# Gated attention and a mixture of experts: the residual addition on two other engines, and another order of the first products

**Profiler page.** One profiled execution on the slowest core, in us unless ns is written; L12 is line 12 of the kernel. 1 busy time (PEld: TensorE's weight loads), 2 busy tenths in 40 slices (PEclk: granted clock), 3 DMA queues, 4 the chain that ended last, 5 costly groups with the idle time before them and its releaser, 6 DMA issues.

```text
span 460.7 us, 11325 instructions
## 1 busy us (share of the span) xinstructions
PE 434.7 (94%) x4376; PEld 357.3 (78%) x4376; DVE 301.2 (65%) x565; ACT 216.1 (47%) x375; POOL 208.9 (45%) x228
## 2 busy tenths in 40 slices
PE   2877999999999999999999999999999999999996
PEld 1755677677776666777888988889888898888986
DVE  7967689999998884367664645546445454454545
ACT  4564578877877884753523223232232322322321
POOL 6663778876877353596371060150240460550000
PEclk9997599999999999999999999999999999999999
DMA  9623021020120300030001010010010000000022
GB/s 222 217 69 141 4 71 46 29 73 31 44 72 22 101 25 2 2 137 2 1 1 68 1 63 6 1 68 1 0 68 0 0 0 0 1 1 0 1 91 93
DMA packets 18452, 20.48 MB, mean 44 GB/s; under 512 B 5096, under 2 KB 17128, under 8 KB 18408
## 3 DMA queue, kind: packets, MB, share of 16 engines
q1 hardware_dynamic: 15912, 19.45, 12.7%
q10 hardware_dynamic: 2496, 0.41, 0.5%
HBM read 11.30 MB, written 2.10 MB: 29 GB/s over the span
## 4 chain that ended last, share of the span: by engine, by line
PE 77%; DVE 15%; issue 5%; DMA 1%; ACT 1%; SPq 0%; POOL 0%; DVEq 0%; ACTq 0%; POOLq 0%
PE PS L1298 64%; DVE MX L1005 6%; PE PS L1426 4%; PE PS L1384 3%; DVE SM L997 2%; PE PS L1410 2%; DVE SM L1000 1%; DVE X L1029 1%; DVE ST L1036 1%; PE PS L1443 1%; PE PS L1325 1%; DMA QK<-Q 1%; DMA X<-in_x 1%; PE PS L1287 1%; DVE ST L907 1%
## 5 line engine op out<-in xcount | busy, mean ns | idle before, releaser
L1190 DVE TENSOR_TENSOR SM<-SM,PS 128x512 f32<-128x512 f32 x64 | 43.8, 687 | 106.0 <-PE PS L1298 62.5
L845 ACT ACTIVATE SM<-PS 128x512 f32<-128x512 f32 x64 | 38.1, 599 | 138.4 <-PE PS L1298 138.4
L1298 PE MATMUL PS<-H2H,WH 128*128 128x512 f32 x256 | 100.5, 393 | 0.0
L1298 PE MATMUL PS<-H2L,WH 128*128 128x512 f32 x256 | 100.0, 391 | 0.0
L1298 PE MATMUL PS<-H2H,WL 128*128 128x512 f32 x256 | 99.8, 390 | 0.0
L1005 DVE TENSOR_REDUCE MX<-PS 128x8 f16<-128x1024 f32 x64 | 77.7, 1214 | 15.0 <-PE PS L1384 14.9
L694 ACT ACTIVATE E<-PS 128x1024 f32<-128x1024 f32 x64 | 65.4, 1022 | 25.3 <-PE PS L1410 24.0
L1298 PE MATMUL PS<-WL,MH 128*128 128x256 f32 x256 | 71.6, 280 | 0.0
L1298 PE MATMUL PS<-WH,MH 128*128 128x256 f32 x256 | 71.6, 280 | 0.0
L1298 PE MATMUL PS<-WH,ML 128*128 128x256 f32 x256 | 71.4, 279 | 0.0
L453 POOL TENSOR_SCALAR WH<-WS 128x512 fp32r<-128x512 f32 x18 | 26.8, 1491 | 70.3 <-PE PS L1298 69.7
(11 more groups left out here) (170 smaller groups left out, 689.2 us busy)
## 6 DMA issues: line engine op xcount, KB each, us to landing
WS<-in_Wexp SPq DMA_DIRECT2D x8, 768.0 KB, 4.4
QK<-Q SPq DMA_DIRECT2D x24, 128.0 KB, 2.1
QK<-K SPq DMA_DIRECT2D x21, 128.0 KB, 2.1
out<-X SPq DMA_DIRECT2D x8, 256.0 KB, 2.2
X<-in_x SPq DMA_DIRECT2D x3, 512.0 KB, 6.1
CTX<-in_ctxT SPq DMA_DIRECT2D x1, 768.0 KB, 6.5
X<-in_x SPq DMA_DIRECT2D x2, 256.0 KB, 4.0
QK<-MT SPq DMA_DIRECT2D x32, 4.0 KB
```

What stands on the lines that cost most here:

```text
L845: nc.scalar.activation(SIL[:, c, :], PS[:, c, :], ACT.Silu).then_inc(silu_done, 1)
L1190: nc.vector.tensor_tensor(MID[:, c, :], SIL[:, c, :], PS[:, 2 + c, :], ALU.mult).then_inc(m_done, 1)
L1298: last = mm(dst, s, m, start=n == 0, stop=n == len(ops) - 1)
```

**Timings so far.**

| what | value |
|---|---|
| median of 3 runs | 463.13 us (460.33 to 463.58) |
| profiled execution, its own time | 462.54 us |
| span of its profile | 460.7 us |
| mean granted TensorE clock | 0.981 |
| busy: TensorE | 434.7 us (94%) |
| busy: VectorE | 301.2 us (65%) |
| busy: ScalarE | 216.1 us (47%) |
| busy: GpSimd | 208.9 us (45%) |

**Computes.**

```python
# x (16, 128, 256), ctx (16, 128, 128), pos (16, 128, 2), 32 heads of 8
h = layernorm(x)
q, k, v = h @ Wq, *split(ctx @ Wkv, 2)          # q and k are turned by an axial rotation from pos
w = softmax(einsum('bqhd,bkhd->bhqk', q, k) / sqrt(8))
x = x + tanh(g_xattn) * (einsum('bhqk,bkhd->bqhd', w, v).reshape(...) @ Wout + bout)
h2 = layernorm(x)
wt = router_weights(h2, Wr, temperature)        # (16, 128, 8)
# 8 experts, F = 256, the first two with low-rank additions to their weights
out = sum_e wt[..., e] * ((silu(h2 @ Wg[e]) * (h2 @ Wu[e])) @ Wd[e])
x = x + tanh(g_ffn) * out
```

**Change tried.** Five things are changed.

1. The residual addition (one VectorE instruction from PSUM) becomes a scaled copy from PSUM to `YS` on ScalarE (`gated`) and an addition on GpSimd (`residual`). TensorE's waits for the free PSUM bank are now on the copy.
2. VectorE also rotates the first keys and computes their low part, which GpSimd did; the statistics of the first normalisation are split differently (parts 2, 2, 4, 8) and stand between the row maxima; the low half of the third hidden pair and its terms move forward.
3. TensorE computes 54 products of a constant tile ahead of the first transposes and 10 behind them.
4. The tables' products of pairs 4 to 7 come one place earlier.
5. The clearing of buffers is shared out anew, the first keys are spread by SyncE instead of ScalarE, and ScalarE's first operations are reordered.

```diff
-    PARTS = [slice(0, 2), slice(2, 4), slice(4, 6), slice(6, 16)]
+    PARTS = [slice(0, 2), slice(2, 4), slice(4, 8), slice(8, 16)]
...
+            def residual(b):                                   # GpSimd
+                pool.wait_ge(y_sb, b + 1)
+                pool.wait_ge(xb_done, b + 1)
+                nc.gpsimd.tensor_tensor(X[:, b, :], X[:, b, :], YS[:], ALU.add).then_inc(x1_done, 1)
...
-            rotate(pool, nc.gpsimd, 0, KW, KR, k_terms, k_turn, k_rot)
-            low16(pool, nc.gpsimd, 0, KR, K16, k_hi, k_lo, k_dma)
...
             def step(i):                                       # GpSimd
+                if live(i - 2):
+                    residual(i - 2)
...
+            def gated(b):                                      # ScalarE
+                act.wait_ge(proj_ps, b + 1)
+                if b:
+                    act.wait_ge(x1_done, b)
+                nc.scalar.activation(YS[:], YBANK[:, 0:D], ACT.Copy, scale=TG2[:, 0:1]).then_inc(y_sb, 1)
...
-            def residual(b):                                   # VectorE
-                dve.wait_ge(proj_ps, b + 1)
-                dve.wait_ge(xb_done, b + 1)
-                nc.vector.scalar_tensor_tensor(X[:, b, :], YBANK[:, 0:D], TG2[:, 0:1], X[:, b, :],
-                                               ALU.mult, ALU.add).then_inc(x1_done, 1)
...
                 if live(r):                                    # VectorE, step
-                    residual(r)
                     stats2_of(r)
...
+            rope(0, KBANK[0], k_ps, KR, KW, k_lo, k_terms)     # VectorE, first part
             shift1(1)
-            stats1_in(2)
-            guess1_of(2)
-            rope(0, KBANK[0], k_ps, KR, KW, k_lo, k_terms)
+            rotate(dve, nc.vector, 0, KW, KR, k_terms, k_turn, k_rot)
             rope(0, HBANK, q_ps, QR, QW, q_lo, q_terms)
+            low16(dve, nc.vector, 0, KR, K16, k_hi, k_lo, k_dma)
             rotate(dve, nc.vector, 0, QW, QR, q_terms, q_turn, q_rot)
...
+            row_max(1, 1)
             rope(2, KBANK[2], k_ps, KR, KW, k_lo, k_terms)
-            row_max(1, 1)
+            hT_low(2)
+            row_max(1, 2)
             stats1_in(5)
             stats1_in(6)
+            row_max(1, 3)
+            rope(2, HBANK, q_ps, QR, QW, q_lo, q_terms)
+            row_max(2, 0)
             stats1_in(7)
             guess1_of(3)
-            row_max(1, 2)
-            hT_low(2)
-            row_max(1, 3)
-            shift1(3)
-            row_max(2, 0)
-            rope(2, HBANK, q_ps, QR, QW, q_lo, q_terms)
...
-                    pe.wait_ge(x1_done, b)                     # TensorE, transpose_o
+                    pe.wait_ge(y_sb, b)
...
+            def warm_up(count):                                # TensorE
+                for n in range(count):
+                    mm(OBANK[:, 0:P], NEG[:], NEG[:], start=True, stop=True)
+
+            pe.wait_ge(neg_ready, 1)
+            warm_up(54)
             transpose_h(0)
+            warm_up(10)
             tables(0)
...
             logits(0, 0)
-            tables(4)
+            tables(5)
             logits(0, 1)
-            tables(5)
+            tables(6)
             transpose_m(0, 0)
             logits(0, 2)
-            tables(6)
             project_v(0)
+            tables(7)
             logits(0, 3)
-            tables(7)
```

More of the change, by code:

```diff
@@ L149, in flamingo_kernel @@
         AT = sb("AT", [P, D])
+        YS = sb("YS", [P, D])
         ATH = sb("ATH", [P, DK * P], F32R)
@@ L191, in flamingo_kernel @@
             sem(n) for n in ("d_gate", "d_pos", "d_lora", "d_id", "d_id16", "d_late", "d_neg")]
+        neg_ready = sem("neg_ready")
         qk_zeroed, va_zeroed, va_ones, consts = sem("qk_zeroed"), sem("va_zeroed"), sem("va_ones"), sem("consts")
@@ L216, in flamingo_kernel @@
         oT_ps, sums_inv, attn, aT_ps = sem("oT_ps"), sem("sums_inv"), sem("attn"), sem("aT_ps")
+        y_sb = sem("y_sb")
         a_hi, a_lo, proj_ps, x1_done = sem("a_hi"), sem("a_lo"), sem("proj_ps"), sem("x1_done")
@@ L278, in _ @@
             sp.dma_start(ID16[:], ident16).then_inc(d_id16, 16)
[L279 to L282, removed]
             sp.dma_start(PW[:, 2, :].rearrange("p (k n) -> p k n", k=DK),
@@ L293, in _ @@
             sp.dma_start(RW[:], Wr.rearrange("(k p) e -> p k e", p=P)).then_inc(d_late, 16)
+            sp.wait_ge(neg_ready, 1)
+            sp.wait_ge(qk_zeroed, 2)
+            for m in range(2):
+                sp.dma_start(KT[ROWS - 1:P:ROWS, m].rearrange("p u n -> p (u n)").rearrange("p (a n) -> p a n", n=P),
+                             NEG[0:SLOTS, :].unsqueeze(1).to_broadcast([SLOTS, 2 * UNITS, P])).then_inc(d_neg, 16)
             def spread_q(m):
@@ L345, in step @@
                     load_low_rank()
+            spread_k(0)
             spread_q(0)
@@ L392, in _ @@
             nc.gpsimd.memset(NHALF[:], -0.5).then_inc(consts, 1)
-            nc.gpsimd.memset(NEG[:], -1.0).then_inc(qk_zeroed, 1)
-            nc.gpsimd.memset(QK[:].rearrange("p a m u n -> p (a m u n)").bitcast(F32), 0.0).then_inc(qk_zeroed, 1)
+            nc.gpsimd.memset(NEG[:], -1.0).then_inc(neg_ready, 1)
+            nc.gpsimd.memset(VA[:, :, :, HD:5 * HD], 0.0).then_inc(va_zeroed, 1)
+            nc.gpsimd.memset(VA[:, :, :, 6 * HD:8 * HD], 0.0).then_inc(va_zeroed, 1)
+            nc.gpsimd.memset(QT.rearrange("p m u n -> p (m u n)").bitcast(F32), 0.0).then_inc(qk_zeroed, 1)
+            pool.wait_ge(va_zeroed, 2)
+            nc.gpsimd.memset(VA[:, :, :, 16], 1.0)
+            nc.gpsimd.memset(VA[:, :, :, 49], 1.0).then_inc(va_ones, 1)
             def c_low(m):
@@ L490, in _ @@
                                     ALU.subtract).then_inc(wv_lo, 1)
-            rotate(pool, nc.gpsimd, 0, KW, KR, k_terms, k_turn, k_rot)
-            low16(pool, nc.gpsimd, 0, KR, K16, k_hi, k_lo, k_dma)
             c_low(2)
             rotate(pool, nc.gpsimd, 1, KW, KR, k_terms, k_turn, k_rot)
-            rstd1_of(2)
             rotate(pool, nc.gpsimd, 1, QW, QR, q_terms, q_turn, q_rot)
             low16(pool, nc.gpsimd, 1, KR, K16, k_hi, k_lo, k_dma)
+            rstd1_of(2)
             low16(pool, nc.gpsimd, 1, QR, Q16, q_hi, q_lo, q_dma)
@@ L501, in first_step @@
                 rotate(pool, nc.gpsimd, 2, KW, KR, k_terms, k_turn, k_rot)
+                low16(pool, nc.gpsimd, 2, KR, K16, k_hi, k_lo, k_dma)
                 rstd1_of(3)
                 low_third(0, 0)
-                low16(pool, nc.gpsimd, 2, KR, K16, k_hi, k_lo, k_dma)
                 pool.wait_ge(wo_hi, 1)
@@ L557, in router @@
                 if rp == 0:
+                    residual(B - 2)
                     pool.wait_ge(c_lo, PAIRS)
@@ L575, in router @@
                 if between is not None:
+                    residual(between[1])
                     norm2(between[1])
@@ L677, in v_evac @@
                 else:
-                    act.wait_ge(va_zeroed, 1)
+                    act.wait_ge(va_zeroed, 2)
                 nc.scalar.activation(VA[:, b % 2].rearrange("p n (s c) -> p n s c", s=2)[:, :, :, 0:HD],
@@ L713, in h2_high @@
                                      H2BANK[m].rearrange("p (k n) -> p k n", k=DK), ACT.Copy).then_inc(h2_hi, 1)
[L715 to L724, removed]
             def split_third(k):
@@ L785, in step @@
                     split_third(SPLIT_STEPS.index(i))
+                if live(t):
+                    gated(t)
                 if i == 2:
@@ L788, in step @@
                     nc.scalar.activation(RWH, RW[:], ACT.Copy).then_inc(rw_hi, 1)
+            norm1(0)
+            norm1(1)
             c_high(0)
             k_weights()
-            norm1(0)
-            norm1(1)
             act.wait_ge(angles, 8)
@@ L796, in _ @@
                                  ANG[:].rearrange("p a b c -> p (a b c)"), ACT.Sin).then_inc(sines, 1)
+            hT_high(0)
             q_weights(0)
-            hT_high(0)
             q_weights(1)
@@ L804, in _ @@
             norm1(3)
+            high16(0, KR, K16, k_rot, k_hi, k_dma)
+            hT_high(1)
             table(1)
-            hT_high(1)
-            high16(0, KR, K16, k_rot, k_hi, k_dma)
+            c_high(2)
             high16(0, QR, Q16, q_rot, q_hi, q_dma)
-            c_high(2)
-            spread_k(0)
             table(2)
-            table(3)
             act.wait_ge(d_gate, 48)
             nc.scalar.activation(TG2[:], GATE[:], ACT.Tanh).then_inc(tanh_done, 1)
+            table(3)
             high16(1, KR, K16, k_rot, k_hi, k_dma)
@@ L872, in _ @@
             low_rank_evac(0, 1)
+            gated(B - 1)
             silu(0, 1)
@@ L946, in find_angles, with clear_k @@
                 nc.vector.tensor_scalar(flat, flat, 3.1415925, -3.1415925, ALU.min, ALU.max).then_inc(angles, 1)
[L948 to L953, removed]
+            def clear_k():
+                nc.vector.memset(KT.rearrange("p m u n -> p (m u n)").bitcast(F32), 0.0).then_inc(qk_zeroed, 1)
             def spread_trig():
@@ L1084, in step @@
```

(49 more changed lines are left out.)

**After the run.** Faster: a run takes 0.66% less time than it did.

| | before | after |
|---|---|---|
| median of 20 runs each | 462.06 us (460.33 to 464.07) | 458.89 us (456.54 to 461.58) |
| ratio | | 0.9934, 95% interval 0.9913 to 0.9956 |
| span of the profile | 460.7 us | 456.9 us |
| that execution's own time | 462.54 us | 458.68 us |
| busy: VectorE | 301.2 us | 295.5 us |

What follows compares the result with a forecast made beforehand. Bound: VectorE and TensorE both full between 60 and 180 us, TensorE alone from 211 us. Sum: 463.1 - 0.4 (front) - 4 (first step) - 2 (steps) = 456.7 us, range 450 to 463.

Steps and rivals of the forecast that it cites:

- the likeliest case: Whole kernel: faster by over 1%, given a chance of 0.66.
- the steps: 14 steps: VectorE loses 0.475 us in each, 6.7 us at most; a third counted, -2 us.
- the first step: TensorE's 2.47 us wait for the third hidden pair's low half nearly goes, low clock shorter or absent: -4 us.
- Whatever is gained before is kept whole: From 211 us on TensorE alone works, back to back; nothing changes there, so earlier gains stay in full.
- the longer way: In each step: ScalarE's copy (0.39 us), GpSimd's addition (0.73), then statistics; claimed to still just fit.
- The feared 0.3 us more in each step: Strongest contrary case: ScalarE's extra copy and GpSimd's late addition delay each step; 467 us with a bad clock; slower over 1%: 0.07.
- The front: Kernel start: products -1.5 us, VectorE's added key work +2.2, its query rotation -1.1; sum about -0.4 us.
- the warm-up's gain: Kernel start: first tables' products take 1.08 us instead of 1.94, keys' products shrink alike; -1.5 us.

**Why the prediction was half right.**

The forecast was 456.7 us, 6.4 us less than the 463.13 then known; measured were 458.89 against 462.06, 3.2 us less. It was inside the range of 450 to 463, but the likeliest case, faster by over 1%, did not come: 0.66% did. One term of the sum was too small (the steps), one too large (the first step), and one was missing (the end of the attention part).

**The main cause of the gain** is the new order of the first step, and behind it the shorter steps, which lose more than half of their gain again at the end. With the first step's order alone in the kernel before, the median fell by 2.3 us (1.1 to 3.2 by the interval), and in the one trace the second step's output copy came at 58.13 us instead of 62.31. Moving the residual addition away from VectorE took 2.6 us from the 14 steps that follow: they last 122.26 us before, 122.22 with the new first-step order alone, 122.24 with every addition put back, and 119.64 to 119.82 in all five traces with the addition on ScalarE and GpSimd.

**"Whatever is gained before is kept whole" failed.** The forecast took the expert part as untouched and had no term for the change of hands between the last step and the experts. There the change costs 1.55 us, in every trace that has it (28.04 to 28.09 us against 26.49 to 26.50). GpSimd runs the router's comparison chain in that place, and the last element's addition stands behind an operation of 2.15 us; VectorE waits 5.96 us for it, with a product that TensorE needs queued behind, and TensorE stops for 1.34 us. With only this last addition back on VectorE the stretch took 26.50 us again and the kernel 456.45 us (six runs). The forecast looked for that collision in the steps, where it judged that the longer way just fits. There it held in the main: VectorE waited for GpSimd 4.3 us in 14 steps, some 0.3 us in each, and the steps still became shorter.

**The steps: right in mechanism, slightly small.** 6.7 us leave VectorE; a third, 2 us, was counted because TensorE has hardly any room. Measured were 2.6 us, 39%. Two readings on the way were off: VectorE is busy for 19 of 20 us only up to 140 us (17.7 and 14.7 of 20 in the two stretches after that), and ScalarE's copy took 0.47 us, not 0.39. The feared 0.3 us more in each step did not come.

**The front: the warm-up's gain came in one trace of two.** The forecast had the first table take 1.08 us instead of 1.94 thanks to the constant products ahead of it, and with the keys' products counted 1.5 us for it. In the first trace of the changed kernel the table took 1.77: TensorE stood still for 1.71 us behind the last constant product, and the granted clock went to 0.50 in the table. In the second trace of the same kernel, after a standstill of 1.70 us, the clock stayed and the table took 1.08. The Trainium skill, "TensorE: Matmul & The Clock Gate", Part 1, says that one kernel shows different counts of matmuls at the low clock from run to run; the two traces agree. But even 1.08 is of little use: VectorE then starts on the keys 1.3 us earlier (12.51 against 13.79 us) and spends it on the keys' rotation and low part that it took over from GpSimd, so the queries' low part ends at 20.6 us instead of 20.7 and the first scores come at 24.51 instead of 24.69. That is -0.2 where -0.4 was forecast; with the low clock it was +0.5 (25.18). In the changed kernel without any constant products the first scores came at 24.62 us, and the ratio was 0.9930, not to be told from 0.9934.

**The first step: the wait went as forecast, the clock only in part, and 4 us were too many.** The 2.47 us that TensorE waited for the low half of the third hidden pair are gone. The low clock did not vanish: with the first step's order alone it lasts 10.2 us instead of 17.1. For all of this 4 us were counted. The one trace of that order alone shows 4.2, but it is of one of its faster executions; its twelve runs show 2.3 by the median. In the changed kernel the term varies too: the second copy came at 59.53 us in one execution and at 57.62 in the other. The slower one has two further low stretches of 3.4 us each, one at the start, where the kernel before was as slow (its first keys' products took 0.41 us instead of 0.28 under a recorded clock of 1.00), and one at about 35 us. Added up, 4.2 + 0.5 + 2.5 - 1.6 = 5.6 us is what the changed kernel gains in its better trace (spans 460.7 and 455.1 us are 5.6 apart), and 3.8 in the other. Over 20 runs its times spread from 456.54 us at a mean granted clock of 0.992 to 461.58 at 0.974, and the median lies between: six runs at 0.974 took 460.35 to 461.58 us, nine at 0.985 or more 456.54 to 459.25.

**What was missing.** Steps and end repeat from trace to trace to 0.2 us, so of the 3.2 us gained by the medians they make 2.6 - 1.55 = 1.1, and some 2.1 us are left for all that comes before the second step. There 4.4 us had been counted. So the 3.2 us short of the forecast are 2.3 before the second step and 1.55 at the end, less 0.6 by which the steps did better. The 1.55 us are shown. The 2.1 us are a remainder and no measurement of their own; the 2.3 us of the first step's order alone agree with them, but with every addition put back on VectorE the median was 457.70 us, 4.4 below the kernel before (2.4 to 5.4 by the interval), and with steps and end as before the change all of that stands before the second step. That kernel's mean granted clock was 0.985 or more in all of its eight runs, and below that in eleven of twenty of the changed kernel. So gains of the size that was counted do come where the clock stays up, and the likely reason for the shortfall is the extra low clock in part of the executions. Why it falls there in some and not in others stays open, and so does whether the moved additions have to do with it.

Nor was it shown in single runs which of the order's parts (the scores of the second element ahead of the third keys, the low half ahead of the maxima, the spread statistics) gives how much, or whether the earlier tables of pairs 4 to 7 and the new sharing out of the clearing of buffers give anything.

**What to carry to other kernels.**

When work is handed to an engine that has room on average, look at what that engine does at each place where the work falls due, above all where one stage hands over to the next: in the steps the additions fitted well enough, and the last one, behind a router chain, gave back 1.55 of 2.6 us. Before a stretch is set against a forecast, look where its execution stands among all runs: the one trace of the first step's order showed 4.2 us where its runs showed 2.3. Cut both traces at instructions that both have and compare the stretches; here they repeat to 0.2 us for the steps and to 0.1 us for the end, while medians of six to twelve runs, with a spread of 2 to 5 us, could not have ordered the variants.

**What the runs showed of the hardware.**

- The same program, executed twice, had TensorE's granted clock low for 17.1 us in one execution and 10.2 us in the other. A standstill of 1.7 us was followed by the low level once and not the other time; with the gap filled by constant products (2.51 us of them) the first table took 1.08 us in the one trace taken.
- Without the constant products the recorded clock is 1.00 from the start, yet the first table took 1.93 to 1.94 us and 128x256 products 0.41 us, up to 13.1, 13.7 and 15.1 us in the three traces; with a recorded 0.50 in the changed kernel they take 0.41 us too, and 0.28 with 1.00. At the start of these traces the length of a product tells the clock, and the record doesn't.
- Warm-up products ahead of such a standstill keep nothing for certain: of four traces with 54 such products ahead of the first transposes and 10 behind, the changed kernel's two have a first table of 1.77 and 1.08 us, the one with the last addition put back 1.92, and the one with all additions put back 1.08.
- An addition of 128x256 takes GpSimd 0.731 us. The rotation's passes of 128x512 take GpSimd 1.27 us and VectorE 0.68 to 0.70 us alone, a ratio of 1.8; where VectorE's pass ran beside GpSimd's it took 1.76 us before the change. The Trainium skill, "GPSIMD Engine Reference", section 3.1, gives a ratio of 1.96 for an addition of 2048 fp32 elements; this case's is a little lower at 512.
